# Two dense feed forwards in a four-layer kernel: the first group of down products waits for its input tiles one at a time

### Which function is being tuned?

```python
# layer 1
h = jnp.einsum('bsd,fd->bsf', x, _ternary(W1)) + b1
h = jax.nn.gelu(h, approximate=False)
out = jnp.einsum('bsf,df->bsd', h, _ternary(W2)) + b2
...
# layer 3, first thing of its feed forward
h = jnp.einsum('bsd,fd->bsf', x, gate_up)
g, u = jnp.split(h, 2, axis=-1)
out = jnp.einsum('bsi,di->bsd', jax.nn.silu(g) * u, down)
```

### What was edited?

Ahead of each half's down products TensorE waited once for all 8 hidden tiles of the half. Now the first of the four groups waits for tile t just ahead of the products of tile t; the other three groups have no such wait, as the first has waited for all tiles. The products, their order and the number of matmuls stay. The wait for the ternary down weights stays where it was.

```diff
                         if making and h == 0:
                             pe.wait_ge(making[3], 2 * making[0])
-                        pe.wait_ge(hidden_ready, (h + 1) * tiles)
                         for q in range(4):
                             n = h * 4 + q
                             if n >= 4:
                                 pe.wait_ge(down_taken, n - 3)
                             for t in range(tiles):
+                                if q == 0:
+                                    pe.wait_ge(hidden_ready, h * tiles + t + 1)
                                 for c, (i, j) in enumerate(pairs):
                                     last = nc.tensor.matmul(bank[4 + q][:, 0:D], hidden[j][:, t, q * P:(q + 1) * P],
                                                             down[i][:, t, :], start=(t == 0 and c == 0),
```

### Where does the old version spend its time?

The page is one execution under the profiler, slowest core; times in us unless marked ns, Lnnn a source line. Parts: engine busy times, 40 slices in busy tenths (PEclk is TensorE's granted clock), DMA queues, the critical chain, the costliest instruction groups (busy, mean ns, idle before and its releaser), DMA issues. The chain is left out here.

```text
span 2418.0 us, 41045 instructions
## 1 busy us (share of the span) xinstructions
PE 2092.0 (87%) x14282; PEld 1593.9 (66%) x14283; DVE 1246.5 (52%) x2342; ACT 974.7 (40%) x1777; POOL 319.2 (13%) x360
## 2 busy tenths in 40 slices
PE   5999999998899596689999878689999994898964
PEld 4777777776788375456666656456777763788964
DVE  5555555555222456477777751257667664411102
ACT  3455554453332124266666622245555552110100
POOL 1111111111201000001000101111121113100002
PEclk9999999998999798699999988789999996999987
DMA  2400000003523600100000035411111103302232
GB/s 69 130 10 10 10 10 10 10 24 137 203 91 113 244 1 3 47 9 4 9 10 0 3 112 155 134 47 40 48 47 44 48 22 114 118 7 101 99 114 64
DMA packets 92719, 149.13 MB, mean 62 GB/s; under 512 B 11562, under 2 KB 68786, under 8 KB 88370
## 3 DMA queue, kind: packets, MB, share of 16 engines
q1 hardware_dynamic: 64984, 116.59, 14.4%
q10 hardware_dynamic: 23808, 20.98, 2.5%
q0 software_dynamic: 3840, 10.49, 1.4%
HBM read 103.33 MB, written 44.70 MB: 61 GB/s over the span
## 5 line engine op out<-in xcount | busy, mean ns | idle before, releaser
L709 PE MATMUL psum<-ident,L_prob 128*128 128x128 f32 x3136 | 426.6, 280 | 45.8 <-ACT L_probT L922 33.8
L709 PEld LDWEIGHTS psum<-ident,L_prob 128*128 128x128 f32 x3136 | 353.2, 142 | 159.6 <-ACT L_prob L860 81.0
L990 DVE TENSOR_REDUCE L_negmax<-psum 128x1 f32<-128x1024 f32 x256 | 301.6, 1220 | 259.8 <-PE psum L666 259.8
L860 ACT ACTIVATE L_prob<-psum,L_negmax 128x1024 f32<-128x1024 f32 x256 | 283.7, 1112 | 296.3 <-DVE L_negmax L990 296.3
L681 PE MATMUL psum<-L_probT,L_V 128*64 128x256 f32 (+2 forms) x3200 | 348.2, 389 | 0.0
L666 PE MATMUL psum<-L_K,L_Q 64*128 64x512 f32 (+1 forms) x2048 | 296.7, 419 | 15.2 <-ACT L_prob L860 7.8
L1138 DVE COPY L_probT<-psum 128x512 f32<-128x512 f32 x392 | 252.5, 685 | 68.0 <-PE psum L709 61.5
L681 PEld LDWEIGHTS psum<-L_probT,L_V 128*64 128x64 f32 (+2 forms) x3200 | 187.6, 131 | 131.5 <-issue 61.8
L922 ACT COPY L_probT<-psum 128x512 f32<-128x512 f32 x392 | 210.7, 585 | 135.7 <-PE psum L709 133.9
L666 PEld LDWEIGHTS psum<-L_K,L_Q 64*128 64x128 f32 (+1 forms) x2048 | 182.2, 188 | 78.8 <-issue 35.1
L860 ACT ACTIVATE L_prob<-L_prob,L_negmax 128x1024 f32<-128x1024 f32 x128 | 147.6, 1153 | 154.8 <-DVE L_negmax L1010 154.8
(11 more groups left out here) (348 smaller groups left out, 2744.4 us busy)
## 6 DMA issues: line engine op xcount, KB each, us to landing
L3f_up_sb<-in_L3f_up SPq DMA_DIRECT2D x8, 1888.0 KB
k_ahead<-ahead_stage ACTq DMA_DIRECT2D x32, 256.0 KB, 3.5
L0f_up_sb<-in_L0f_up SPq DMA_DIRECT2D x8, 1024.0 KB
v_ahead<-values_stage ACTq DMA_DIRECT2D x32, 256.0 KB, 2.8
L_k_raw<-k_ahead SPq DMA_DIRECT2D x16, 512.0 KB, 3.3
L_V<-v_ahead SPq DMA_DIRECT2D x16, 512.0 KB, 3.3
L3f_down_sb<-in_L3f_down SPq DMA_DIRECT2D x8, 944.0 KB
L_mraw<-in_L_mask SPq DMA_DIRECT2D x2, 2048.0 KB, 19.9
```

What stands on the lines that cost most here:

```text
L709: last = nc.tensor.transpose(TR[i][:, j * P:(j + 1) * P], prob[:, s % att.probs, kt * P:(kt + 1) * P], ident[:])
L860: nc.scalar.activation(prob[:, s % att.probs, :], src, ACT.Exp, bias=negmax[:, s:s + 1], accum_out=sums[:, s:s + 1]).then_inc(prob_ready, 1)
L990: nc.vector.tensor_reduce(negmax[:, s:s + 1], SPAN[s % 2], AX_X, ALU.max, negate=True).then_inc(max_ready, 1)
```

### How fast was the old version?

| | |
|---|---|
| time, median of 3 (lowest to highest) | 2411.0 us (2406.76 to 2411.3) |
| the profiled execution: its time, its span | 2419.74 us, 2418.0 us |
| TensorE matmuls busy | 2092.0 us (87% of the span) |
| VectorE / ScalarE / GpSimd busy | 1246.5 / 974.7 / 319.2 us |
| mean granted TensorE clock | 0.929 of full speed |
| layer 1 down products (line 1562), first and last start | 940.4 and 971.8 us |
| layer 3 down products (line 1562), first and last start | 2072.8 and 2125.8 us |

### Did it help?

The edit hardly moved the run time (-0.42%).

The changed kernel takes 2401.5 us (median of 19 runs, 2389.26 to 2407.81) against 2411.14 us of the kernel before (19 runs, 2403.88 to 2420.28): ratio 0.9958, 95% interval 0.9945 to 0.9972, about 10.1 us less (6.8 to 13.3). Behind the change the lines of the kernel moved by one: line 1562 is now 1563.

The account below looks back on a forecast made before the run. TensorE was taken to set the pace in layer 3, the chain ScalarE, VectorE, TensorE in layer 1. Filled waits of 8.3 us plus 1 us for the clock, about 9 us, gave 2402 us, range 2396.5 to 2407.5.

Parts of the forecast that it names:

- That the stages sit on the path: Layers 1 and 3 around the change: nothing else runs beside the pacing engines, so time saved there should reach the end.
- Layer 3, 2.5 us per half from 21 moved products: Layer 3 down products: seven tiles of 3, 0.12 us apart, just fit the 2.6 us idle time; 5.0 us in both halves.
- Layer 1, first half, 1.6 us, bounded by the weights: Layer 1, first half: wait for the last down weights stays; first product starts at 938.77 instead of 940.37 us, 1.6 us.
- Layer 1, second half, 1.7 us: Layer 1, second half: 14 products at 0.12 us move into a wait of 3.7 us, saving 1.7 us.
- The clock, 1 us in all: Filled waits may keep the clock up: perhaps 1.5 us more per layer 3 half, little in layer 1; 1 us added.
- The fill: Layers 1 and 3: first group's products of ready tiles fill TensorE's four waits for the last hidden tile, 8.3 us.
- The way to the other side: Other stages: shifted low-clock stretches, 1.5 us each; ten more would outweigh the gain, about 2417 us; slower: 0.03.

### Why was the prediction right?

The kernel was predicted at 2402 us, range 2396.5 to 2407.5, and took 2401.5 us, 10.1 us less than before. The main cause is what was forecast: the first group of down products ran in time in which TensorE had waited for the last hidden tile, and this time reached the end. By the traces the two dense stages are 4.6 and 6.2 us shorter, of which about 8.2 us is the products that moved into the waits and about 2.6 us, net, a higher clock behind them. The clock's part was sized too small, at 1 us. That the forecast lay within 0.5 us of the median is in part luck: its terms sum to 9.3 us, the stages gave 10.8 us in the trace, and the timed gain is known to within 3.3 us.

Point by point:

- **That the stages sit on the path.** Right. From the last down product to TensorE's next product 6.5 us passed in layer 1 and 1.06 us in layer 3, before as after, so the time saved was handed on in full. With the new wait in layer 1 alone, layer 1 took 41.1 us against 45.8 and layer 3 stayed at 80.7 us (80.8); the kernel's ratio was 0.9981 (0.9961 to 1.0001). With it in layer 3 alone, layer 3 took 73.8 us and layer 1 stayed at 45.5 us, ratio 0.9986 (0.9964 to 1.0007). Each interval includes 1, so the two parts are shown separately by the stage lengths and not by the times; by the ratios they are 4.6 and 3.4 us. That nothing else runs beside layer 3's products was not so: GpSimd was busy for 14.9 us of that stage and the DMA engines for 0.37, moving rows and weights of the experts. It held nothing back, as the 1.06 us show.
- **Layer 3, 2.5 us per half from 21 moved products.** Right. With the new wait in layer 3 alone the second half's up products ran at full clock, as before; there the stretch from the first up product to the first down product fell from 25.08 to 22.31 us, 2.8 us. That is the idle time of 2.60 us and the slow take-up of the first product; 0.25 us comes back as a longer gap ahead of the eighth tile's products, and 2.5 us is left.
- **Layer 1, first half, 1.6 us, bounded by the weights.** Right: that wait for the last piece of ternary weights stayed and now ends the idle time (3.16 us of the 4.71), and the first down product comes 12.79 us after the first up product where it came after 14.33, 1.5 us sooner. Nothing more was gained in that half: its down products took 11.08 us (11.01 before) with a mean granted clock of 0.85 in both.
- **Layer 1, second half, 1.7 us.** Too small. From the first up product to the last down product the half went from 20.43 to 17.30 us, 3.1 us less. Before, sixteen distances between its down products were 0.21 to 0.23 us; after, three were, each just behind a wait. The prediction said of layer 1 that TensorE still idles between tiles and that the clock would therefore give little. Two idle times of 0.65 us did remain, and yet the mean granted clock of its down products went from 0.81 to 1.00, worth the other 1.4 us.
- **The clock, 1 us in all.** This is the term that was mis-sized. The fill was forecast at 8.3 us and gave about 8.2 (2.5 us twice, 1.5 and 1.7), and the stages gave 10.8 us in the trace, so the clock gave about 2.6 us, net. In layer 3 the down products ran at 1.00 instead of 0.89 and 0.88. That this is caused by the filled wait was shown by filling it with 23 throwaway products and moving nothing: the down products shrank by 1.5 us in each half all the same, 2.9 us together. Layer 3 as a whole took 78.7 us against 80.8, as a longer slow start of its first up products (11 long distances instead of 7) cost 0.9 us. The prediction had named 1.5 us per half as possible and then discounted it. Of the 3 us that the clock gave in layer 3, 1.6 us was lost again in the profiled execution to a slow start of the second half's up products: nine starts 0.43 us apart instead of 0.23 after an idle time of 1.72 us. With the new wait in layer 3 alone, which is the same code there, this did not happen, nor with the throwaway products, nor with half of the products moved. So it is not a fixed price of the change; what sets it off is open. Without it the stages would have gained about 12.4 us, some 4.2 of them by the clock.
- **The way to the other side.** The prediction feared that low-clock stretches would be shifted onto other stages. Stretches do wander: outside the two dense stages six profiled executions took between 2276.3 and 2294.9 us. The work there is the same in all of them, and the changed kernel had the shortest of the six; over 19 runs each the gain was 6.8 to 13.3 us, which leaves no room for a loss elsewhere of the size of the gain. What moves single stretches in other stages was not tried.

The Trainium skill, "TensorE: Matmul & The Clock Gate", section "What's actually happening", says that the clock gate follows how busy TensorE has recently been. The traces agree: the 23 throwaway products alone brought layer 3's down products from 0.89 and 0.88 to 1.00. The same section says that how many matmuls run slow at a start varies between runs of the same kernel. The traces agree with this too: at the start of layer 3's first up products, whose code is the same in all six kernels profiled, 7, 8, 6, 12, 11 and 7 distances were long.

### What carries over to other kernels?

Where an engine waits once for a whole set of tiles and then works on them in order, waiting tile by tile in the first pass is worth, per wait, the smaller of the idle time and the work on the tiles that are already made; count it from the trace before building (here 21 x 0.12 = 2.5 us in an idle time of 2.6 us), and look for a second wait in the same place that stays (here the weights). Then look at the spacing of the matmuls behind the idle time: if it doubles there, a filled wait can give back that stretch as well (1.5 us beside 2.5 us here), and it may be enough to fill half of it. It does not do so where a wait stays: in layer 1's first half 3.16 us of waiting for the weights were left, and the doubled spacing stayed. For gains of a few us in a kernel whose executions scatter by 19 us outside the stage, cut the traces at the same instructions and compare the stretches.

### What did the runs show of the hardware that was not expected?

- An idle time of 2.60 us ahead of layer 3's down products was followed by 16 or 17 products at the lower level in every case where it stood (before, and with layer 1 alone, both halves). With 1.16 us of idle time after 12 moved products there were none, in both halves.
- The length of the idle time did not decide alone. With half of the products moved, layer 1's second half idled for 2.70 us after 8 moved products, and its down products behind it still ran at 0.12 us:

```profile
962.29 0.28 PE L1563 MATMUL psum<-tern,L1f_hidden_low 128*128 128x256 f32 x1
965.27 0.39 PE L1563 MATMUL psum<-tern,L1f_hidden_high 128*128 128x256 f32 x1 [2.70 <-DVE L1f_hidden_low L1623]
965.49 0.28 PE L1563 MATMUL psum<-tern,L1f_hidden_low 128*128 128x256 f32 x1
965.61 0.28 PE L1563 MATMUL psum<-tern,L1f_hidden_high 128*128 128x256 f32 x1
```

- The same idle time of 1.72 us ahead of layer 3's second up products was followed by the slow start (nine starts 0.43 us apart) once, in the profile of the whole change, and by distances of 0.23 us in the other five profiles.
